# Three projection blocks of 128 rows ahead of the first attention's scores

### What is the reference?

```python
qkv = (x @ qkv_w.T + qkv_b).reshape(B, L, nw, 3, HEADS, HEAD_DIM)
qkv = jnp.transpose(qkv, (3, 0, 4, 2, 1, 5))
q, k, v = (qkv[0], qkv[1], qkv[2])
q = q.reshape(B, HEADS, nw, Q_STRIDE, L // Q_STRIDE, HEAD_DIM).max(axis=3)
logits = jnp.einsum('bhwqd,bhwkd->bhwqk', q, k) * scale
attn = jax.nn.softmax(logits, axis=-1)
o = jnp.einsum('bhwqk,bhwkd->bhwqd', attn, v)
o = jnp.transpose(o, (0, 3, 2, 1, 4)).reshape(B, -1, DIM_OUT)
return o @ proj_w.T + proj_b
```

### What does the change do?

Q's rows 0 to 127 make one block ("head"), K's rows 0 to 127 a second ("key"), and the last 64 rows of K and of Q together a third ("tail"): six blocks, 30 passes. All six stand ahead of the scores. The weights are loaded in that order, in four pieces more finely cut. Pairs 0 to 3 of heads now lie in one tile, 4 and 5 in another; the biases are moved to match by five small ScalarE copies. A unit takes its two pairs from the pairs (0,4), (1,5) or (2,3). A score pair with a unit of the third kind waits between its halves, since pairs 2 and 3 lie on different partitions but write one bank. The last attention takes its heads and stacks in the matching order.

```diff
-HEADS = [2 * pair + e for j in range(GP) for pair in (j, j + GP) for e in range(2)]
+HEADS = [2 * pair + e for pair in (0, 4, 1, 5, 2, 3) for e in range(2)]
...
+        HEADB, TAILB, KEYB = (2, 7), (1, 3), (0, 4)
...
+        STACK_ORDER = (1, 2, 0)
+        HEAD_AT, TAIL_AT, KEY_AT = (1, 6), (3, 5), (2, 4)
+        UNIT_PAIRS = ((0, 4), (1, 5), (2, 3))
...
-                    sp.dma_start(wb[:, C:2 * C], wb_d[:, C:2 * C]).then_inc(wk_in, 16)
+                    sp.dma_start(wb[:, 128:320], wb_d[:, C:2 * C]).then_inc(wk_in, 16)
+                    sp.dma_start(wb[:, 320:384], wb_d[:, 128:C]).then_inc(wk_in, 16)
...
+            def high_passes(bank, tb, c):
+
+                n, o = slice(tb * 512, (tb + 1) * 512), ps[:, bank, :]
+                wh, wb_ = wah[:, c], wbh[:, c]
                 pe.wait_ge(x_high, 2 * tb + 1)
+                nc.tensor.matmul(o, wh, xah[:, n], start=True, stop=False)
                 pe.wait_ge(x_low1 if tb else x_low, 1)
+                nc.tensor.matmul(o, wh, xal[:, n], start=False, stop=False)
                 pe.wait_ge(x_low1 if tb else x_low, 2)
+                nc.tensor.matmul(o, wb_, xbhl[:, n], start=False, stop=False)
+
+            def low_passes(bank, tb, c):
+                n, o = slice(tb * 512, (tb + 1) * 512), ps[:, bank, :]
+                wl, wb_ = wal[:, c], wbl[:, c]
+                nc.tensor.matmul(o, wl, xah[:, n], start=False, stop=False)
+                nc.tensor.matmul(o, wb_, xbhl[:, n], start=False, stop=True).then_inc(proj_done, 1)
...
                 for i in range(2):
+                    if i and any(n % GP == 2 for n in units):
+                        pe.wait_ge(half_done, sum(any(n % GP == 2 for n in (2 * o, 2 * o + 1)) for o in range(p + 1)))
...
+                    if i == 0 and any(n % GP == 2 for n in units):
+                        last.then_inc(half_done, 1)
...
-            project_q((2, 3), 0, (0, 1))
+            project_first()
             pe.wait_ge(wk_high, 2)
-            k_high_passes(0, 0, 0)
-            k_high_passes(1, 0, 1)
+            high_passes(KEYB[0], 0, KEY_COLS)
+            high_passes(TAILB[0], 0, TAIL_COLS)
             pe.wait_ge(wk_low, 2)
-            k_low_passes(0, 0, 0).then_inc(k_done, 1)
-            k_low_passes(1, 0, 1).then_inc(k_done, 1)
-            project_k(K1B[0], 1, 0)
-            pe.wait_ge(q_pooled, 2)
-            project_k(K1B[1], 1, 1)
+            low_passes(KEYB[0], 0, KEY_COLS)
+            low_passes(TAILB[0], 0, TAIL_COLS)
+            project(KEYB[1], 1, KEY_COLS)
+            project(TAILB[1], 1, TAIL_COLS)
+            project(HEADB[1], 1, HEAD_COLS)
             keep_warm(5, WARM_SCORES)
             pe.wait_ge(q_low, 2)
             pe.wait_ge(k_low, 2)
             score_pair(0)
             score_pair(1)
-            project_q(Q1B, 1, (0,))
             pe.wait_ge(tri_in, 16)
             for n in range(U):
                 pe.wait_ge(exp_done, n + 1)
                 if n < 2:
                     pe.wait_ge(k_low, n + 3)
+                    pe.wait_ge(q_pooled, n + 2)
...
                 turn(n)
                 if n == 0:
-                    project_q(Q1B, 1, (1,))
                     pe.wait_ge(wv_low, 2)
-                    pe.wait_ge(q_pooled, 3)
                     values(0, 0)
...
             pool_q(0, 0)
+            dve.wait_ge(cols_fixed, 1)
+            dve.wait_ge(tails_zero, 2)
             pool_q(0, 1)
...
             low_k(1, 0)
             unit_max(0)
             unit_max(1)
+            low_k(1, 1)
+            pool_q(1, 1)
             unit_max(2)
-            low_k(1, 1)
+            unit_max(3)
             pool_q(1, 0)
-            unit_max(3)
-            pool_q(1, 1)
             bias_q(1)
...
             act.wait_ge(cols_in, 16)
+            nc.scalar.activation(qkb[0:HC, 0, :], biases[0:HC, 0, :], ACT.Copy)
+            for rows_, src, j in ((96, 0, 0), (0, 32, 1), (32, 64, 1)):
+                nc.scalar.activation(qkb[rows_:rows_ + 32, j, :], biases[src:src + 32, 1, :], ACT.Copy)
+            masks = slice(COLS["hm"][0], COLS["hm"][0] + 4)
+            nc.scalar.activation(cols[96:128, masks], cols[0:32, masks], ACT.Copy).then_inc(cols_fixed, 1)
```

More of the change, by code:

```diff
@@ L85, in audio_tower @@
         SC, TR, OB, HB = (0, 1, 2), (3, 4), (6, 7), (5, 2)
-        SC1, TR1, OB1 = (0, 1, 2, 5), (4, 3), (7, 6)
-        VB = (7, 6, 7, 0)
-        K1B, Q1B = (4, 3), (7, 6)
+        SC1, TR1, OB1 = (0, 1, 2, 5), (4, 3), (6, 7)
+        VB = (6, 7, 6, 0)
+        HEADB, TAILB, KEYB = (2, 7), (1, 3), (0, 4)
         VALUES_AT, COPY_V_AFTER = {5: 2, 8: 3}, {5: 2, 8: 3}
@@ L138, in row @@
             return rows[:, at:at + n]
+        qkb = sb("qkb", [128, 2, 2])
         va = sb("va", [128, N // 128, H, 32])
@@ L182, in audio_tower @@
             ("of_winbl", [128, ZXD - SH], F32),
-            ("khl", [HC, 2, 2, N], F32R), ("qp", [HC, 2, 2, L // 2], F32), ("qmhl", [HC, 2, 2, 2, L], F32R),
+            ("khl", [128, 2, 2, N], F32R), ("qp", [128, 2, 2, L // 2], F32), ("qmhl", [128, 2, 2, 2, L], F32R),
             ("otA", [128, W, G3 * QW], F32),
@@ L224, in audio_tower @@
         w_high, w_low, x_high, x_low = sem("w_high"), sem("w_low"), sem("x_high"), sem("x_low")
-        x_low1 = sem("x_low1")
+        x_low1, half_done = sem("x_low1"), sem("half_done")
         wk_high, wk_low, warm = sem("wk_high"), sem("wk_low"), sem("warm")
@@ L228, in audio_tower @@
         bv_done = sem("bv_done")
-        k_done, k_high, k_low = sem("k_done"), sem("k_high"), sem("k_low")
-        q_done, q_pooled, q_biased = sem("q_done"), sem("q_pooled"), sem("q_biased")
+        proj_done, k_high, k_low = sem("proj_done"), sem("k_high"), sem("k_low")
+        q_pooled, q_biased, tails_zero, cols_fixed = (sem("q_pooled"), sem("q_biased"), sem("tails_zero"),
+                                                      sem("cols_fixed"))
         q_high, q_low = sem("q_high"), sem("q_low")
@@ L292, in by_vector, with scores_of @@
             return n % 3 == 2 if n < U else n % 3 == 0
-        def score_bank(n):
-            return SC1[n % 4] if n < U else SC[n % 3]
+        HEAD_AT, TAIL_AT, KEY_AT = (1, 6), (3, 5), (2, 4)
+        PAIR_AT = [divmod(32 * p, 128) for p in range(PAIRS)]
+        ROWS_OF = (slice(0, 128), slice(0, 64))
+        UNIT_PAIRS = ((0, 4), (1, 5), (2, 3))
+        def scores_of(n):
+            bank = SC1[n % 4] if n < U else SC[n % 3]
+            return ps[:, bank, :].rearrange("p (a n) -> p a n", a=2)
         def turn_bank(n):
@@ L355, in _ @@
             sp.wait_ge(q3_high, 4)
-            for j in range(GP):
+            for j in STACK_ORDER:
                 stack_q(sp, qst3, q3m, 0, j, qk3_stacked[j])
                 stack_q(sp, qst3, q3m, 2, j, qk3_stacked[j])
-                if j == 0:
+                if j == STACK_ORDER[0]:
                     sp.wait_ge(q3_low, 4)
@@ L369, in _ @@
             sp.wait_ge(stored, 16 * T2)
-        QK3_STACKED, QK3_STACKED_P = (16 * 5, 16 * 4, 16 * 4), (16, 16 * 2, 16 * 2)
+        QK3_STACKED, QK3_STACKED_P = (16 * 4, 16 * 5, 16 * 4), (16 * 2, 16, 16 * 2)
         @block.tensor
         def _(pe):
-            def qk_by_high(bank, at, tb):
-                c, n, o = slice(at, at + HC), slice(tb * 512, (tb + 1) * 512), ps[0:HC, bank, :]
+            HEAD_COLS, KEY_COLS, TAIL_COLS = slice(0, 128), slice(128, 256), slice(256, 384)
+            def high_passes(bank, tb, c):
+                n, o = slice(tb * 512, (tb + 1) * 512), ps[:, bank, :]
+                wh, wb_ = wah[:, c], wbh[:, c]
@@ L381, in qk_by_high @@
                 pe.wait_ge(x_high, 2 * tb + 1)
[L382 to L386, removed]
+                nc.tensor.matmul(o, wh, xah[:, n], start=True, stop=False)
                 pe.wait_ge(x_low1 if tb else x_low, 1)
-                nc.tensor.matmul(o, wah[:, c], xal[:, n], start=False, stop=False)
+                nc.tensor.matmul(o, wh, xal[:, n], start=False, stop=False)
@@ L389, in qk_by_low @@
                 pe.wait_ge(x_low1 if tb else x_low, 2)
-                nc.tensor.matmul(o, wbl[:, c], xbhl[:, n], start=False, stop=False)
-                return nc.tensor.matmul(o, wbh[:, c], xbhl[:, n], start=False, stop=True)
+                nc.tensor.matmul(o, wb_, xbhl[:, n], start=False, stop=False)
[4 more added lines that the diff above has]
+                nc.tensor.matmul(o, wb_, xbhl[:, n], start=False, stop=True).then_inc(proj_done, 1)
@@ new lines, in project_first @@
+            def project_first():
+                o, c = ps[:, HEADB[0], :], HEAD_COLS
+                pe.wait_ge(x_high, 1)
+                nc.tensor.matmul(o, wah[:, c], xah[:, 0:512], start=True, stop=False)
+                nc.tensor.matmul(o, wal[:, c], xah[:, 0:512], start=False, stop=False)
+                pe.wait_ge(x_low, 1)
+                nc.tensor.matmul(o, wah[:, c], xal[:, 0:512], start=False, stop=False)
+                pe.wait_ge(x_low, 2)
```

(96 more changed lines are left out.)

### What does the profiler show before the change?

How to read it: one execution, slowest core, us unless ns; L and a number is a source line. 1 busy time by engine, 2 the same in 40 slices (tenths; PEclk the granted TensorE clock), 3 DMA queues, 4 the chain that set the end, 5 groups by cost and what they waited for, 6 DMA issues and landing times.

```text
span 113.0 us, 2509 instructions; the slowest of 8 cores (111.0 to 113.0 us)
## 1 busy us (share of the span) xinstructions
PE 103.6 (92%) x949; PEld 75.8 (67%) x953; DVE 72.0 (64%) x179; ACT 62.9 (56%) x143; POOL 52.2 (46%) x79
## 2 busy tenths in 40 slices
PE   5999699999999889999799998999899998999870
PEld 2347258787779568679567784565599996686560
DVE  0068556977976775768957915566462468597552
ACT  2444825967858690078898031650374949899400
POOL 8400998999999100620902002570779986000000
PEclk9999999999999999999999999999999999999998
DMA  2999999992050000000000000000008982000002
GB/s 53 172 204 297 217 240 225 422 339 108 8 122 3 9 0 0 3 0 6 0 0 0 0 6 0 0 0 6 0 0 167 221 198 44 6 0 0 0 0 70
DMA packets 4489, 8.88 MB, mean 79 GB/s; under 512 B 973, under 2 KB 2509, under 8 KB 4350
## 3 DMA queue, kind: packets, MB, share of 16 engines
q1 hardware_dynamic: 3630, 7.82, 26.7%
q10 hardware_dynamic: 656, 0.46, 1.8%
q0 software_dynamic: 192, 0.46, 1.7%
HBM read 6.42 MB, written 0.20 MB: 59 GB/s over the span
## 4 chain that ended last, share of the span: by engine, by line
PE 73%; DMA 6%; DVE 6%; issue 4%; POOL 4%; ACT 3%; SPq 2%; DVEq 0%; POOLq 0%
PE ps L396 11%; PE ps L454 10%; DMA xb<-in_xb_dram 6%; PE ps L757 5%; PE ps L444 5%; PE ps L609 4%; PE ps L819 4%; PE ps L474 3%; PE ps L808 3%; PE ps L785 2%; PE ps L543 2%; PE ps L652 2%; PE ps L679 2%; PE ps L823 2%; PE ps L796 1%
## 5 line engine op out<-in xcount | busy, mean ns | idle before, releaser
L1318 ACT ACTIVATE prob<-ps,nmax 128x256 f32<-128x256 f32 x48 | 19.8, 478 | 6.7 <-DVE nmax L936 6.3
L936 DVE TENSOR_REDUCE nmax<-ps 128x2 f32<-128x512 f32 x24 | 15.8, 681 | 9.3 <-PE ps L444 3.5
L396 PE MATMUL ps<-onesb 128*128 128x512 bf16 (+1 forms) x73 | 19.7, 412 | 1.7 <-POOL onesb L1476 1.3
L454 PE MATMUL ps<-tri,prob 128*128 128x128 f32 x96 | 15.3, 282 | 0.5 <-ACT prob L1318 0.5
L396 PEld LDWEIGHTS ps<-onesb 128*128 128x128 bf16 x77 | 7.6, 106 | 9.9 <-issue 3.5
L454 PEld LDWEIGHTS ps<-tri,prob 128*128 128x128 f32 x96 | 10.5, 141 | 2.8 <-ACT prob L1318 1.4
L1546 POOL TENSOR_TENSOR rs<-vv,mhalf 128x2 f32<-128x2 f32 (+1 forms) x5 | 3.2, 646 | 7.4 <-DVE vv L1022 7.3
L474 PE MATMUL ps<-probT,va 128*32 128x64 f32 x192 | 5.2, 225 | 0.9 <-DVE probT L945 0.9
L1587 POOL TENSOR_TENSOR w<-w 128x576 f32<-128x576 f32 x3 | 4.2, 1416 | 4.0 <-DVE yhat L1215 4.0
L444 PE MATMUL ps<-khl,qmhl 32*128 32x256 f32 x72 | 5.6, 292 | 0.0
L1562 POOL TENSOR_TENSOR a<-a,tri 128x768 f32<-128x768 f32 x2 | 2.9, 1470 | 5.2 <-DVE a L1104 5.2
(11 more groups left out here) (281 smaller groups left out, 280.5 us busy)
## 6 DMA issues: line engine op xcount, KB each, us to landing
w<-in_w_dram SPq DMA_DIRECT2D x1, 1728.0 KB, 16.6
qst<-q3m SPq DMA_DIRECT2D x7, 128.0 KB, 3.3
w<-in_w1a_dram SPq DMA_DIRECT2D x1, 672.0 KB, 12.8
xa<-in_xa_dram SPq DMA_DIRECT2D x2, 256.0 KB, 4.8
rows<-in_rows_dram SPq DMA_DIRECT2D x1, 486.0 KB, 11.6
wina<-in_wina_dram SPq DMA_DIRECT2D x1, 451.0 KB, 7.3
winb<-in_winb_dram SPq DMA_DIRECT2D x2, 225.5 KB, 9.3
w<-in_w1b_dram SPq DMA_DIRECT2D x1, 341.2 KB
```

The costliest lines, as they stand in the source:

```text
L396: nc.tensor.matmul(ps[:, bank, 0:n], onesb[:, 0:128], onesb[:, 0:n], start=True, stop=True)
L454: last = nc.tensor.transpose(ps[:, turn_bank(n), kc * 256 + i * 128:kc * 256 + (i + 1) * 128], prob[:, n % 3, i * 256 + kc * 128:i * 256 + ...
L936: nc.vector.tensor_reduce(nmax[:, n % 4, :], ps[:, score_bank(n), :].rearrange("p (a n) -> p a n", a=2), AX.X, ALU.max, negate=True).then_ ...
L1318: last = nc.scalar.activation(prob[:, n % 3, i * 256:(i + 1) * 256], ps[:, score_bank(n), i * 256:(i + 1) * 256], ACT.Exp, bias=nmax[:, n ...
```

### What were the times without the change?

| | |
|---|---|
| median of 3 runs | 114.69 us (114.24 to 114.75) |
| the profiled execution's own time | 114.87 us |
| its span (slowest core; the 8 cores: 111.0 to 113.0) | 113.0 us |
| TensorE busy | 103.6 us, 92% |
| TensorE weight loads (overlap the matmuls) | 75.8 us, 67% |
| VectorE busy | 72.0 us, 64% |
| ScalarE busy | 62.9 us, 56% |
| GpSimd busy | 52.2 us, 46% |
| chain that ended last, TensorE's share | 73% |

### What did the forecast say?

TensorE was taken as an in-order queue behind the late low part of x's second half. 114.69 + 1.0 (later scores) + 0.5 (drains) = 116.2 us; predicted 116.1 us, range 114.2 to 117.5.

### Did it help?

Run time went up by 2.9%.

The changed kernel took 119.98 us (median of 6 runs, 117.19 to 125.09) against 114.67 us before (6 runs, 114.24 to 114.75): slower, ratio 1.0291 with a 95% interval of 1.0212 to 1.037. The ratio leaves out executions in which one die fell far behind the other, so that it rests on 118.57 and 117.19 us; the median counts all six. The profiled execution took 118.57 us, its slowest core (6) a span of 116.8 us.

A forecast was written before the change was run, and what follows sets the result against it.

The forecast's parts named there:

- The ten passes: Between first scores (16.58 us) and first transposes (19.44): they filled a wait; five fewer behind the transposes give back 1.15 us.
- the chain: Maximum and exponential between first scores and first transposes: stays as long, so the first transposes come near 20.8 us.
- The gate: TensorE waits until 14.12 us for x's second half's low part; 13 instead of 7 passes behind it, scores 1.4 us later.
- Cutting the weight load in pieces: Ahead of x in the load queue: one more weight load may add a few tenths to the scores' start.
- What is left of the later scores: Behind the first transposes: five fewer passes nearly level TensorE, but 1.0 us of the scores' delay is kept.
- The vector queue: Behind the late scores: a K split, two poolings, two maxima; the second values block and next maxima wait for it.
- The drains between the halves of four score pairs: Four of six score pairs: about 0.2 us each, 0.5 us in all where TensorE is the limit.

### Why was the prediction wrong in size?

The prediction said slower, 116.1 us (114.2 to 117.5); the kernel took 119.98 us, 5.3 us more than before instead of 1.4. The direction was right, the size not.

**Main cause: the granted clock.** The ten passes that had stood behind the first scores, five on either side of the first transposes, had kept TensorE busy while the first maxima and exponentials were made. Without them it waits 0.67, 0.39 and 1.12 us within some 7 us, and on some cores the granted clock then falls to half: in the profile on three cores behind the first of these waits and on one behind the third (0.66 between 18 and 24 us and 0.61 between 24 and 32 us on the slowest core). 21 of 48 cores had a mean clock below 0.99, against 1 of 160 before, at least one in every execution, and the slowest core, which gives the time, was each time one of them. Three runs show it. With all three waits filled by matmuls on constants, with nothing else changed, 30 of 32 cores kept the clock and the median fell from 119.98 to 116.85 us: against the kernel before, timed beside each, from 5.3 us above it (114.67) to 1.7 above it (115.12). The ratio to the kernel before fell from 1.0291 to 1.0151, so by this measure the clock is about half of the loss. With a wait of 1.00 us put into the kernel before at the same place, 6 of 32 cores lost the clock, some in each of the four executions, and the time was 117.15 us, though the cores that kept it lost only 0.3 us. And with the wide blocks kept but the last one moved back behind the first scores, the fall came on three cores of the profile behind the one wait that was left.

**The step that failed.** The prediction saw that the ten passes "filled a wait" and put the price of that wait at its length: the chain "stays as long", so TensorE waits and goes on. It did not ask what a wait does to the clock of the work behind it, and its sum has no term for that. The waits themselves are 2.2 us, in place of 2.3 us of passes; what follows on the slowest core is some 3.7 us more than the 1.6 us that the change costs a core which keeps its clock.

**Point by point.**

- The gate, where TensorE waits for the late half of x: six more passes behind it were to bring the scores 1.4 us later. The six passes are there (12.80 to 16.64 us, against 14.12 to 16.58 on the slowest cores of the two profiles), but over all eight cores the scores start at 16.4 instead of 15.8 us in the mean. The term was 0.6, not 1.4. The prediction took it from the one core of eight on which TensorE waited for the second half of x before. On the other seven the 20 passes of the first half last until it is there. On core 1 of the kernel before, the passes that need its low part follow without a wait:

```profile
12.31 0.39 PE L388 MATMUL ps<-xal,wah 128*96 128x512 f32 x1
12.54 0.39 PE L390 MATMUL ps<-xbhl,wbl 128*96 128x512 f32 x1
```

In the changed kernel 15 passes of the first half stand ahead, and all eight cores wait for the second half, 0.4 to 1.3 us (0.38 on core 1). As many passes as before, 30, stand ahead of the scores; on most cores what is new is this wait. Cutting the weight load in pieces did not delay x, as was feared: its low part is ready at 12.5 instead of 13.0 us in the mean of the eight cores. Why earlier wasn't tried.

- What is left of the later scores, 1.0 us: on cores that keep the clock the span is 113.8 instead of 112.2 us, 1.6 us more. Of this 0.6 us lies ahead of the scores and about 0.8 behind them: from the first scores to the last score pair it is 18.1 to 18.2 us on the four undisturbed cores of the profile, against 17.4 on every core before. The vector queue does hold TensorE up, as was forecast: the second wait, 0.39 us, ends with a pooling on VectorE. Moving the last block back behind the first scores takes 1.2 of the 1.6 us away (112.6).
- The drains between the halves of four score pairs: 0.2 us each was forecast, 0.5 in all. A drained pair takes 1.29 us against 0.97, 0.32 us each, and adding two more made the way from the first scores to the last pair 0.65 us longer. The mechanism was right, the size of one too small by 0.12 us; how many of the change's own four lie on the path wasn't tried.

So 1.0 + 0.5 = 1.5 us was about right for a core that keeps its clock, where 1.6 us was measured, but in part by luck: less of it than forecast comes from the later start of the scores, and more from what lies behind them. The remainder of the 5.3 us is the clock of the slowest core.

The Trainium skill, "TensorE: Matmul & The Clock Gate", section "What's actually happening", says that "the default state is throttled, and activity releases the throttle", and in the section "A second HAM failure mode: psum-queue depth-cycling" that an engine which is idle briefly but often between groups of matmuls can swing between the two clocks. The traces agree with the second: waits of at most 1.12 us each, and the clock at 1.00 or 0.50, on some cores and not on others in the same execution. With the first they agree in part: on the slowest core the clock stayed at half for some 10 us, in most of which TensorE was shown 90% busy or more.

What stays open: why the kernel with only the first wait filled was worse (125.3 us, 26 of 48 cores low) than the one with none filled (119.98 us, 21 of 48); the times of single executions overlap (120.9 to 129.31 and 117.19 to 125.09 us). Where the fall comes does not settle it. Of the three cores that fell right behind the first wait, two recovered within some 4 us and lost nothing against their neighbours (the fourth score pair 10.9 to 11.0 us behind the first scores, as on a core at full clock), but the third kept the half clock for some 10 us and lost some 2.7 us (13.7). Of the three that fell behind the third wait when the first was filled, two recovered within some 4 us and one only at 39 us. The wait for the second half of x is a further one that the change adds on most cores. No core of the changed kernel's profile fell there, but one did in each of two others (with the first wait filled, 0.52 between 14 and 16 us; with six drains, 0.72 between 12 and 18 us). So behind which wait the low cores fell is known for the four in the profile and not for the other 17. Open too is one execution of 129.27 us of the kernel with all waits filled, in which two cores had a mean clock of 0.84 and 0.83.

### What carries over to other kernels?

Before work is taken out of TensorE's queue, look at what it was standing in front of: if it filled a wait, taking it out saves little there (here 2.2 us of waits for 2.3 us of passes) and can bring the half clock to the work behind. With eight cores and the slowest one counted, read the granted clock of all cores first, and the median span of those that kept it beside the time: here 1.6 us of 5.3 were in the schedule, and the rest was not visible on an undisturbed core. Read an arrival on all cores, too: here, before the change, the slowest core was the only one on which TensorE waited for the second half of x. When a saving leaves waits behind, either put useful passes into them (the block behind the scores) or, failing that, matmuls on constants.

### What did the runs show of the hardware that was not expected?

- Waits can be far shorter than the stretch of half clock they bring: with one wait of 1.00 us put into the kernel before, passes on one core stood 0.42 instead of 0.23 us apart behind it for some 3.5 us (6 of 32 cores low).
- The fall differed from core to core in one execution: of eight cores of the changed kernel, one fell for some 10 us, two for about 3 us, one later for about 3 us, and four kept the full clock through this part.
- A half clock in a stretch that waits anyway cost nothing here: two cores at 0.65 and 0.67 of the clock between 19.4 and 24 us ended at 113.5 and 113.3 us, as their neighbours at full clock (113.3 to 114.4).
- A drain between matmuls on different partitions that write one bank cost 0.32 us here (a score pair of 12 matmuls took 1.29 us with it and 0.97 without).
